# Decoder layer: the MLP's second product with the Gelu's output as its weights, rows coming out as rows, and its bias moved into cross attention's rows

## The diff under test

The second product takes the Gelu's output as its weights, 128 rows of a sequence at a time, and w_f2 as the moving operand, so that its result has rows on the partitions. The copy on ScalarE with the bias (with oT, its tile), and the transposes back are gone; VectorE adds Y to the product in place. Products alternate between banks B2 and B3. The second bias ffb2 is added once to cross attention's own bias (row 3 of gb), so that Y carries it; since Y is also the input of the first product, w_f1 transposed times ffb2 is taken from the first bias, by four products of one column and a subtraction at the start of the MLP. The transposes of the rows of s + 1 come behind the router's product instead of first in the step, and go to B1f instead of B0 (from step 1 on).

```diff
--- before.py
+++ after.py
@@ -105,7 +105,7 @@
         w_f2 = sb("w_f2", [128, FF // 128, D])
         b_f1 = sb("b_f1", [128, FF // 128])
         b_f2 = sb("b_f2", [128, 1])
-        gb = sb("gb", [128, 6, D])
+        gb = sb("gb", [128, 7, D])
         w_rt = sb("w_rt", [E, D])
         w_r = sb("w_r", [128, E])
         b_r = sb("b_r", [128, E])
@@ -176,6 +176,7 @@
         s_init, s_small = sem("init_done"), sem("small_transposed")
         s_wt, s_wtc, s_wf = (sem(n) for n in ("wd_transposed", "wd_copied", "wf_product"))
         s_prep2, s_prep = sem("later_weights_ready"), sem("weights_ready")
+        s_gb, s_bf, s_bfd = sem("bias_row_summed"), sem("bias_product"), sem("bias_ready")
         s_pad = sem("pair_buffers_padded")
 
         mn = ["stats", "aggr", "cent", "veps", "rstd", "xn", "xo_ps", "xo", "proj", "hi", "v", "lo", "t1", "rot",
@@ -190,7 +191,7 @@
         pa.update({n: Signal(sem(f"pair_{n}"), -NP) for n in ("cxT_ps", "cxT", "nm")})
         s_ctx = [sem("ctx_loaded0"), sem("ctx_loaded1")]
 
-        NW2 = 4 + 2 + 4 + 6 + 2
+        NW2 = 4 + 2 + 4 + 7 + 2
 
         block = ctx.enter_context(nc.Block())
 
@@ -912,7 +913,7 @@
                 for p4 in range(4):
                     step(eng, p4, lambda d: cross, *(4 * t + (first + p4 + d) for d in AHEAD), None)
 
-        fn = ["y", "yT_ps", "yT", "h_ps", "h", "o_ps", "o", "b_ps", "r", "st", "ag", "ve", "rs", "n", "g",
+        fn = ["y", "yT_ps", "yT", "h_ps", "h", "o_ps", "r", "st", "ag", "ve", "rs", "n", "g",
               "f", "x2", "st2", "ag2", "ve2", "rs2", "n2", "t_ps", "t", "l_ps", "l"]
         f = {n: Signal(sem(f"mlp_{n}")) for n in fn}
         Vf = V[:].rearrange("p a c r -> p (a c r)")
@@ -932,6 +933,7 @@
         ve4b = sb("ve4b", [128, QW])
         rs4b = sb("rs4b", [128, QW])
         NHC = FF // 128
+        out2 = (B2[:], B3[:])
 
         tT = QKT[:].rearrange("r a b t g k -> r (a b t g k)").bitcast(F32)[:, 0:2 * QW * 128].rearrange(
             "r (a n) -> r a n", a=2)
@@ -965,19 +967,21 @@
 
         def mlp_pe_step(pe, s, p, runs):
             q = 1 - p
-            if runs(1):
+
+
+            early = isinstance(s, int) and s < 1
+
+            def rows():
                 pe.wait_ge(f["y"].sem, f["y"].at(s + 2))
-                pe.wait_ge(f["l"].sem, f["l"].at(s - 3))
                 pe.wait_ge(f["yT"].sem, f["yT"].at(s + 1))
+                if runs(-3):
+                    pe.wait_ge(f["t"].sem, f["t"].at(s - 2))
                 for b in range(QW):
-                    mm = pe.transpose(B0[:, b * 128:(b + 1) * 128], yb[:, q, b, :], id32[:])
+                    mm = pe.transpose((B0 if early else B1f)[:, b * 128:(b + 1) * 128], yb[:, q, b, :], id32[:])
                 mm.then_inc(f["yT_ps"].sem, 1)
-            if runs(-1):
-                pe.wait_ge(f["o"].sem, f["o"].at(s))
-                pe.wait_ge(f["r"].sem, f["r"].at(s - 1))
-                for b in range(QW):
-                    mm = pe.transpose(B3[:, b * 128:(b + 1) * 128], oT[:, q, b * 128:(b + 1) * 128], id32[:])
-                mm.then_inc(f["b_ps"].sem, 1)
+
+            if runs(1) and early:
+                rows()
             for c in range(NHC):
                 if runs(0):
                     if c == 0:
@@ -993,27 +997,35 @@
                     mm.then_inc(f["t_ps"].sem, 1)
             if runs(-3):
                 pe.wait_ge(f["t"].sem, f["t"].at(s - 2))
-                if runs(1):
-                    pe.wait_ge(f["yT"].sem, f["yT"].at(s + 2))
-                else:
-                    pe.wait_ge(f["l"].sem, f["l"].at(s - 3))
+                pe.wait_ge(f["l"].sem, f["l"].at(s - 3))
                 for b in range(QW):
                     mm = pe.matmul(B0[:, b * E:(b + 1) * E], tT[:, p, b * 128:(b + 1) * 128], w_r[:],
                                    start=True, stop=True)
                 mm.then_inc(f["l_ps"].sem, 1)
+            if runs(1) and not early:
+                rows()
             if runs(0):
-                pe.wait_ge(f["o"].sem, f["o"].at(s))
-                for c in range(NHC):
-                    pe.wait_ge(f["h"].sem, f["h"].at(NHC * s + c + 1))
-                    mm = pe.matmul(B2[:], w_f2[:, c, :], hT[:, p, c, :], start=(c == 0), stop=(c == NHC - 1))
+
+                pe.wait_ge(f["r"].sem, f["r"].at(s - 1))
+                for b in range(QW):
+                    for c in range(NHC):
+                        if b == 0:
+                            pe.wait_ge(f["h"].sem, f["h"].at(NHC * s + c + 1))
+                        mm = pe.matmul(out2[p][:, b * 128:(b + 1) * 128], hT[:, p, c, b * 128:(b + 1) * 128],
+                                       w_f2[:, c, :], start=(c == 0), stop=(c == NHC - 1))
                 mm.then_inc(f["o_ps"].sem, 1)
 
         def mlp_act_step(act, s, p, runs):
             q = 1 - p
-            if runs(1):
+            early = isinstance(s, int) and s < 1
+
+            def rows():
                 act.wait_ge(f["yT_ps"].sem, f["yT_ps"].at(s + 2))
                 act.wait_ge(f["h_ps"].sem, f["h_ps"].at(NHC * s))
-                act.activation(yT[:, q, :], B0[:], ACT.Copy).then_inc(f["yT"].sem, 1)
+                act.activation(yT[:, q, :], B0[:] if early else B1f, ACT.Copy).then_inc(f["yT"].sem, 1)
+
+            if runs(1) and early:
+                rows()
             for c in range(NHC):
                 if runs(0):
                     act.wait_ge(f["h_ps"].sem, f["h_ps"].at(NHC * s + c + 1))
@@ -1027,16 +1039,14 @@
                     act.activation(tT[:, p, :], B1f, ACT.Copy)
                     act.activation(T[:, bass.ds(QW * (s - 3), QW), :], B1f.rearrange("p (b t) -> p b t", b=QW),
                                    ACT.Copy).then_inc(f["t"].sem, 1)
-            if runs(0):
-                act.wait_ge(f["o_ps"].sem, f["o_ps"].at(s + 1))
-                act.wait_ge(f["b_ps"].sem, f["b_ps"].at(s - 1))
-                act.activation(oT[:, p, :], B2[:], ACT.Identity, bias=b_f2[:, 0:1]).then_inc(f["o"].sem, 1)
+            if runs(1) and not early:
+                rows()
 
         def mlp_dve_step(v, s, p, runs, beside=None):
             i = s - 1
             if runs(-1):
-                v.wait_ge(f["b_ps"].sem, f["b_ps"].at(s))
-                v.tensor_tensor(rb[:], B3[:].rearrange("t (b d) -> t b d", b=QW), Y[:, bass.ds(QW * i, QW), :],
+                v.wait_ge(f["o_ps"].sem, f["o_ps"].at(s))
+                v.tensor_tensor(rb[:], out2[1 - p].rearrange("t (b d) -> t b d", b=QW), Y[:, bass.ds(QW * i, QW), :],
                                 ALU.add).then_inc(f["r"].sem, 1)
                 v.wait_ge(f["r"].sem, f["r"].at(s))
                 apart(v)
@@ -1337,6 +1347,9 @@
                 ins = v.tensor_copy(w[:].rearrange("p a (h d) -> p a h d", d=DH),
                                     w_raw[:, c:c + 2, :].rearrange("p a (d h) -> p a h d", d=DH))
             ins.then_inc(s_prep2, 1)
+
+
+            v.tensor_tensor(gb[:, 3, :], gb[:, 3, :], gb[:, 6, :], ALU.add).then_inc(s_gb, 1)
             latent_attention(v, dve_mla, NP // 2, NP - 3)
 
             v.wait_ge(mla["aggr"].sem, mla["aggr"].at(NP))
@@ -1360,8 +1373,11 @@
             pair_loop(v, dve_pair, False)
             pair_steps(v, dve_pair, NP - 4, NP + 4)
             pair_loop(v, dve_pair, True)
-            pair_steps(v, dve_pair, 2 * NP - 4, 2 * NP + 3)
-
+            pair_steps(v, dve_pair, 2 * NP - 4, 2 * NP)
+
+            v.wait_ge(s_bf, 1)
+            v.tensor_tensor(b_f1[:], b_f1[:], SS[:, 0, 0, 0:NHC], ALU.subtract).then_inc(s_bfd, 1)
+            pair_steps(v, dve_pair, 2 * NP, 2 * NP + 3)
             v.wait_ge(pa["done"].sem, pa["done"].at(NP + 2))
             mlp_steps(v, mlp_dve_step, 1, 2)
             v.wait_ge(pa["done"].sem, pa["done"].at(2 * NP))
@@ -1421,11 +1437,17 @@
 
             pair_steps(pe, pe_pair, 2 * NP - 1, 2 * NP, 0)
             pe.wait_ge(pa["qkB"].sem, pa["qkB"].at(2 * NP))
+            pe.wait_ge(pa["max"].sem, pa["max"].at(8 * NP))
+            pe.wait_ge(pa["mT"].sem, pa["mT"].at(2 * NP))
+            for c in range(NHC):
+                mm = pe.matmul(SS[:, 0, 0, c:c + 1], w_f1[:, c * 128:(c + 1) * 128], b_f2[:], start=True, stop=True)
+            mm.then_inc(s_bf, 1)
             mlp_steps(pe, mlp_pe_step, -1, 0)
             pair_steps(pe, pe_pair, 2 * NP - 1, 2 * NP, 1)
             pair_steps(pe, pe_pair, 2 * NP, 2 * NP + 1)
             pair_steps(pe, pe_pair, 2 * NP + 1, 2 * NP + 2, 0)
             pe.wait_ge(pa["exp"].sem, pa["exp"].at(8 * NP))
+            pe.wait_ge(s_bfd, 1)
             pe.wait_ge(pa["O"].sem, pa["O"].at(2 * NP))
             mlp_steps(pe, mlp_pe_step, 0, 1)
             pair_steps(pe, pe_pair, 2 * NP + 1, 2 * NP + 2, 1)
@@ -1436,7 +1458,6 @@
             mlp_steps(pe, mlp_pe_step, 14, NQ + 1)
 
             pe.wait_ge(f["h"].sem, f["h"].at(NHC * NQ))
-            pe.wait_ge(f["o"].sem, f["o"].at(NQ))
             pe.wait_ge(f["r"].sem, f["r"].at(NQ))
             moe_pe(pe, -1, 1)
```

(4 more changed lines are left out.)

## The program it belongs to

```python
x = layer_norm(x + sa, g1, b1)
ca = mha(x, enc_output, q2W, w2W, o2W, mask=mask)
x = layer_norm(x + ca, g2, b2)                         # cross attention's rows, Y in the kernel
h = jax.nn.gelu(x @ ffW1 + ffb1, approximate=False)
ff = h @ ffW2 + ffb2
x = layer_norm(x + ff, g3, b3)                         # added to the stream, then a layer norm
...
# and the mixture of experts: router logits of the normed rows, top 6 of 16, weighted expert products
```

## Baseline

| what | value |
|---|---|
| time, median of 3 runs | 1323.87 us (1321.71 to 1325.39) |
| the profiled execution's own time | 1325.87 us |
| its span in the profile | 1324.0 us |
| TensorE (PE) busy over the span | 1206.6 us, 91% |
| VectorE (DVE) busy | 1145.4 us, 87% |
| ScalarE (ACT) busy | 985.9 us, 74% |
| GpSimd (POOL) busy | 712.2 us, 54% |
| mean granted clock of TensorE | 0.98 |

### One profiled run, no edit

The page is one execution under the profiler, slowest core; times in us unless marked ns, Lnnn a source line. Parts: engine busy times, 40 slices in busy tenths (PEclk is TensorE's granted clock), DMA queues, the critical chain, the costliest instruction groups (busy, mean ns, idle before and its releaser), DMA issues.

```text
span 1324.0 us, 51199 instructions
## 1 busy us (share of the span) xinstructions
PE 1206.6 (91%) x19272; PEld 821.5 (62%) x19272; DVE 1145.4 (87%) x3001; ACT 985.9 (74%) x1912; POOL 712.2 (54%) x1258
## 2 busy tenths in 40 slices
PE   6999999977899998999999999998999988999998
PEld 4666667655677777777777777776455544444443
DVE  5999999976999999998888888885587888999997
ACT  3999999974888888888888888886444435666665
POOL 5555555522466666654443444435433425777776
PEclk8999999996999999999999999998999997999999
DMA  7200000000000000000000000000000000000000
GB/s 177 72 3 3 3 3 4 3 2 2 3 3 3 2 3 2 3 7 14 18 15 17 14 14 17 14 11 3 0 1 0 0 1 10 19 21 21 19 20 23
DMA packets 26107, 18.92 MB, mean 14 GB/s; under 512 B 3904, under 2 KB 23344, under 8 KB 25904
## 3 DMA queue, kind: packets, MB, share of 16 engines
q1 hardware_dynamic: 25024, 15.83, 4.4%
q10 hardware_dynamic: 880, 0.17, 0.1%
HBM read 11.80 MB, written 4.19 MB: 12 GB/s over the span
## 4 chain that ended last, share of the span: by engine, by line
PE 44%; issue 19%; POOL 19%; DVE 10%; ACT 5%; POOLq 1%; DVEq 1%; DMA 0%; ACTq 0%; SPq 0%
PE SS L1199 4%; PE PB L1205 4%; PE B L1008 4%; PE B L1199 4%; PE SS L986 4%; PE SS L1205 4%; DVE negm L747 3%; PE PB L262 3%; PE PB L582 2%; ACT QKT L735 2%; PE B L563 2%; POOL r L892 2%; POOL rstd L467 2%; POOL rstdc L845 2%; DVE QKT L824 2%
## 5 line engine op out<-in xcount | busy, mean ns | idle before, releaser
L747 DVE TENSOR_REDUCE negm<-SS 128x8 bf16<-128x1024 f32 (+1 forms) x256 | 302.2, 1180 | 36.9 <-PE SS L520 35.1
L884 POOL TENSOR_TENSOR r<-r,mvc 128x256 f32<-128x256 f32 x64 | 39.2, 613 | 216.6 <-DVE mvc L832 216.6
L528 PE MATMUL SS<-mT,sel 32*128 32x128 bf16 (+1 forms) x2048 | 150.9, 223 | 0.4 <-ACT T L664 0.4
L532 PE MATMUL SS<-QKT 32*128 32x128 f16 (+1 forms) x2048 | 143.6, 216 | 0.0
L520 PE MATMUL SS<-QKT 32*128 32x128 f16 (+1 forms) x2048 | 100.9, 215 | 18.3 <-DVE negm L747 11.5
L532 PEld LDWEIGHTS SS<-QKT 32*128 32x128 f16 (+1 forms) x2048 | 110.1, 112 | 0.1
L1240 POOL TENSOR_TENSOR P<-P 128x512 f32<-128x512 f32 x64 | 81.0, 1266 | 51.7 <-ACT P L1225 51.7
L528 PEld LDWEIGHTS SS<-mT,sel 32*128 32x128 bf16 (+1 forms) x2048 | 106.4, 111 | 1.8 <-ACT T L664 1.0
L520 PEld LDWEIGHTS SS<-QKT 32*128 32x128 f16 x2048 | 71.9, 92 | 46.3 <-DVE negm L747 30.7
L1225 ACT ACTIVATE P<-B,gate 128x128 f32<-128x128 f32 x256 | 69.7, 384 | 35.8 <-PE B L1199 35.8
L1225 ACT ACTIVATE P<-SS,gate 128x128 f32<-128x128 f32 x256 | 69.5, 381 | 24.6 <-PE SS L1199 22.5
(11 more groups left out here) (220 smaller groups left out, 3762.5 us busy)
## 6 DMA issues: line engine op xcount, KB each, us to landing
out_dram<-O SPq DMA_DIRECT2D x64, 64.0 KB, 1.5
cx<-in_ctx SPq DMA_DIRECT2D x32, 120.0 KB, 2.1
mask_rows<-in_mask_Bx1xS2x_bk SPq DMA_DIRECT2D x1, 960.0 KB, 11.1
X<-in_x SPq DMA_DIRECT2D x2, 256.0 KB, 3.1
w_f<-in_L_xattn_ffW SPq DMA_DIRECT2D x2, 256.0 KB, 3.1
gb<-in_L_xattn_g SPq DMA_DIRECT2D x3, 64.0 KB, 5.0
gb<-in_L_xattn_b SPq DMA_DIRECT2D x3, 64.0 KB, 5.3
id<-in_c_ident SPq DMA_DIRECT2D x1, 64.0 KB, 1.9
```

The lines of the kernel that those rows point to most:

```text
L528: pe.matmul(SS[0:nkt, 2 + j % 2, h, :], sel[r, NG * bt + h, 0:nkt], mT[r, :], start=True, stop=False)
L532: mm = pe.matmul(SS[0:nkt, 2 + j % 2, h, :], QKT[r, p, bt, 1, h, 0:nkt], QKT[r, p, bt, 0, h, :], start=False, stop=True)
L747: v.tensor_reduce(negm[:, 2 * u:2 * u + 2, NG * b:NG * b + NG], SS[:, 0:2, :, 0:nk], AX, ALU.max, negate=True).then_inc(pa["max"].sem, 1)
```

## Forecast, written ahead of the run

The prediction took TensorE to bound the MLP's steps: some 14 steady steps save 0.9 us each, 12.6 us, with about 1 us gained and 1 us lost at the ends; 1323.9 - 12.5 = 1311.4 us. Predicted 1311.5 us, range 1307 to 1319.5.

## On the chip

The kernel now needs 0.99% less time.

| | kernel before | changed kernel |
|---|---|---|
| time, median | 1324.63 us (1321.71 to 1325.53) | 1310.60 us (1309.88 to 1313.39) |
| ratio to before | | 0.9901 [0.9883, 0.9919] |
| span of the profiled execution | 1324.0 us | 1308.3 us |
| mean granted clock | 0.980 | 0.981 |

What follows compares the result with a forecast made beforehand.

Steps and rivals of the forecast that it cites:

- wait for ScalarE's copy: In each MLP step TensorE stands still 0.42 us ahead of the transposes back, waiting for ScalarE's copy; the change removes this.
- four transposes back: TensorE's four transposes back to rows in each MLP step, removed by the change, take 0.49 us on TensorE's chain.
- new form of the product: Second product as 32 passes of 128 columns takes 3.7 us against 3.68 us for 8 of 512, so nothing is lost.
- TensorE bounds the MLP's step, before and after: In the MLP's steps, about 140 us, TensorE is the bound, busy 19.24 of 20 us; afterwards it will have 8.8 us.
- The loads of weights stay hidden over 32 in a row: Second product: loads stay hidden; otherwise up to 0.19 us a pass, product 6.1 us, kernel about 1346 us; slower 0.06.
- The new place of the next rows' transposes only changes the order: In the MLP step, moving the transposes of the next rows behind the router only changes the order; no time was put on it.
- VectorE is the next limit, below 8.8 us: In the MLP step VectorE, without its 1.45 us wait for the transposes, needs about 8.2 us, below TensorE's 8.8 us.
- Ends of the stage: The MLP's last steps' shorter way out gives about 1 us; small made-up-bias products and waits at its start cost about 1 us.

## Afterwards

### Why the prediction was right

The changed kernel took 1310.6 us, the forecast was 1311.5 us. The main cause: in each MLP step TensorE no longer stands waiting for ScalarE's copy (0.64 us, some 0.05 us of it by the new order) and no longer makes four transposes back to rows (0.44 us), and it pays 0.14 us for the new form of the second product. Since TensorE's chain sets the step, the step went from 9.67 to 8.73 us, 10.3 us in eleven steady steps; from the first product of the MLP to the end the two profiles differ by 13.8 us. The parts were isolated one at a time:

| part, us of a step | said | measured | by which comparison |
|---|---|---|---|
| wait for ScalarE's copy | 0.42 | 0.64 | all work of the kernel before kept, the transposes back made later and those of the next rows moved as in the change: step 9.67 to 9.03, kernel 1316.4 us |
| four transposes back | 0.49 | 0.44 | then the transposes and the copy left out, product in its old form, its result left transposed: 9.03 to 8.59, kernel 1309.3 us |
| new form of the product | 0 | -0.14 | new form: 8.59 to 8.73, kernel 1310.6 us |
| sum | 0.9 | 0.94 | |

- **TensorE bounds the MLP's step, before and after.** Right. In the changed kernel no matmul of a steady step has an idle time in front, and with four transposes added to each of its steps the step grew by their full 0.44 us and the kernel to 1318.7 us.
- **The wait is 0.42 us.** Right in kind, mis-sized: it is 0.64 us. The forecast took the idle time that the profile prints, which begins where the last matmul is taken to end, some 0.16 us after the next one could have started. By starts, the next rows' transposes are followed by the transposes back after 1.02 and 0.94 us in turn, where 0.44 us is the work: 0.54 us of wait on the mean. Another 0.05 us is that the transposes behind a wait take 0.49 us instead of 0.44; the forecast had this in its 0.49 us for them. The last 0.05 us is not the wait but the old place of the next rows' transposes, which the compared kernel also gave up.
- **The new form costs nothing.** Nearly: 3.58 us instead of 3.43. The forecast compared durations, 3.68 and 3.7 us, which have the tails in them. The misses are +0.22 us (wait), -0.05 us (transposes) and -0.14 us (form), and they cancel to 0.03 us of a step. That is luck: the sum was better than its terms.
- **The loads of weights stay hidden over 32 in a row.** Right, and this decided the sign. Each load lasts 0.19 us and they follow at 0.11 us. At 0.19 us apiece the product would have taken 6.1 us, 2.5 us more than measured; over 14 steps that is 35 us (an estimate), and the kernel would have been slower than before. The Trainium skill, "TensorE: Matmul & The Clock Gate", Part 2 (the step on LDWEIGHTS), has the engine pull the next weights ahead of matmuls in flight into a background buffer; the trace agrees as far as the overlap goes, with full 128 x 128 weights, and does not show the buffer. Its section "Back-to-back issue gap" gives about 81 ns a matmul for such pairs at 128 columns; the float32 passes measured here take 112 ns, and the measurement decides.
- **The new place of the next rows' transposes only changes the order.** Wrong as a statement, without effect on the sum. The order matters in both kernels and in opposite directions. Alone in the kernel before the new order costs 5 us (1329.6 us; step 10.06 us), because these transposes had filled 0.44 us of the time in which TensorE waits for ScalarE. In the changed kernel it gains: with the old order put back the kernel took 1315.3 us, and its MLP stage 2.4 us more. Of these, 0.75 us is one wait for VectorE's read of the router's logits, 0.7 us is two early steps in which TensorE reached the product before its last Gelu, and some 0.5 us is 0.05 us in each of ten steady steps; the rest, 0.4 us, lies in the same early steps.
- **VectorE is the next limit, below 8.8 us.** Consistent: in the changed kernel it waits at most 0.48 us in a step of 8.73 us, so it needs about 8.25 us where the forecast had 8.2, and in the kernel with a step of 8.59 us it still did not hold TensorE. Where it does begin to hold was not measured.
- **Ends of the stage.** The way out of the last steps was put at a gain of 1 us and the start at a loss of 1 us. In the profiles the stretch after the last steady step is 1.9 us shorter, of which 1.37 us is the one step still in it (9.63 to 8.26 us) and 0.5 us what comes after, and the stretch ahead of the MLP's first product 0.5 us longer. The latter is no more than what single profiles differ by; the bias products were not isolated. The forecast's terms (14 steps of 0.9 us, plus 1, less 1) add up to 12.6 us, where it subtracted 12.5.

### What to carry to other kernels

Price an in-order engine's work by the distance between starts, not by durations or by printed idle times: tails overlap, and here the printed idle time left out about 0.16 us of a wait of 0.50 to 0.58 us. Before a block is moved away from a wait, ask what it filled and which bank or buffer its new place delays: the same transposes placed two products later made the kernel 10 us slower (1335.4 us), and with the next rows' transposes moved too, and to another bank, 8 us faster than before (1316.4 us). Where the output of a product has to be turned anyway, exchanging the roles of weights and moving operand cost 0.14 us a step here and saved, with the new order, the transposes, the copy and the wait, 1.08 us together.

### What the runs showed of the hardware that was not expected

- A float32 pass of 128 columns with weights of its own costs 0.112 us in a long row (32 in 3.58 us), one of 512 columns 0.43 us (8 in 3.43 us): four times as many loads of 0.19 us cost 4% more in all.
- Kernels with the same work on TensorE up to the same late product of cross attention reached it between 899.23 and 904.45 us in eight profiles. A difference of 2 us between single profiles says nothing until it is placed in a stretch.
